# Local attention and feed-forward of a two-layer block: heads in two groups of four, 64-row score products, keys and values in alternating halves, new orders on four engines

### What does this kernel compute?

```
for l in range(2):                        # 8 heads of 64, windows of 128 rows
    q, k, v = split(shift_token(x) @ wqkv[l])      # shift: the right half of the
    q, k = rotary_xpos(l2norm(q) * qs, l2norm(k) * ksc)   # features comes from the row before
    sim = 8 * q @ [k_before, k].T         # 128 x 256 per head and window, masked
    x = x + (softmax(sim) @ [v_before, v]) @ wo[l]
    h = layer_norm(shift_token(x)) * lg + lb
    a, g = split(h @ w1[l] + b1[l])       # 256 -> 2 x 682
    x = x + (a * gelu(g)) @ w2[l] + b2[l]
out = x1 + gb * x
```

### What does the change do?

- `half`, `windows` and the `turn`s give way to `rounds`: each engine has one string of steps; the number behind a step is by how many units it lags. `X:0` is round n's unit of X, `Y:1` the unit of Y begun in the round before.
- Heads come in two groups, a (0 to 3) and b (4 to 7). Projections, squares, sums, rotary steps, powers, transposes, copies, scores and maxima are done by group: `ga` projects q and k of group a into one bank, `gb` those of b; `v` follows. A step with `_` is the first part of the step without.
- `qz` becomes `qT` without zeros: the scores are products over 64 rows, rows 0 to 63 for even heads and 64 to 127 for odd ones, and the two go to different banks (`score_place`).
- `kT` and `v` are written to the half `t % 2`, and the mask has the matching variant (`maskv`, three of them, loaded once); the copies of POOL go. ScalarE copies k too (`kca`, `kcb`).
- u1 is kept for both halves; the row from the window before comes by a product with `wrap` into the same bank (`E`), and layer norm reads the shifted half from PSUM. `ush` and `crow` go. ScalarE scales `hlT` of both streams.
- `w1`, gelu, product and `w2` go in three parts (`w10` to `w12`, `ge`, `ac`, `w20` to `w22`).
- `tab` has two buffers, loaded one window ahead. SP's order is otherwise the same.

```diff
+        UNITS = PAIRS * NT * LAYERS
+
+        def rounds(order, do):
+
+            steps = [(step[:-1], int(lag)) for step, lag in (word.split(":") for word in order.split())]
+            names = [word.split(":")[0][-1] for word in order.split()]
+            for n in range(-1, UNITS + 2):
+                for (step, lag), name in zip(steps, names):
+                    if 0 <= n - lag < UNITS:
+                        do(step, X if name == "X" else Y, n - lag)
+
+        def unit(n):
+
+            l, it = n % LAYERS, n // LAYERS
+            return l, it, it // NT, it % NT
+
+        def score_place(h):
+
+            return (2, 0)[h // 4] + h % 2, h // 2 % 2 * 2 * P, slice(h % 2 * LD, (h % 2 + 1) * LD)
+
+        P_BANK = (2, 3, 0, 1)
+        G_BANK = (3, 1, 0)
...
+            def tables(it):
+
+                if it > 1:
                     for w in S:
+                        for name in ("s_rope0", "s_rope1"):
+                            sp.wait_ge(w[name], (it - 1) * LAYERS * 4)
+                            sp.nop(nofuse=True)
+                sp.dma_start(tab[:, it % 2].rearrange("p l a d -> p (l a d)"),
+                             tab_d[it % NT]).then_inc(s_tab_in[it % 2], 16)
...
+                elif name in ("sa", "sb"):
+                    pe.wait_ge(w[f"s_qkT{g}"], n * 2 + 2)
+                    if g == 0:
                         pe.wait_ge(w["s_vev"], n + 1)
-                    for h in (2 * int(name[1]), 2 * int(name[1]) + 1):
-                        mm = pe.matmul(psum[:, bk + h // 2, (h % 2) * 2 * P:(h % 2 + 1) * 2 * P], w["qz"][:, h, :],
-                                       w["kT"][:, l, h // 2, :], start=True, stop=True)
-                    mm.then_inc(w["s_s_ps"], 1)
-                elif name == "p":
-                    for h in range(LH):
-                        if h % 2 == 0:
-                            pe.wait_ge(w["s_pn"], n * 4 + (h // 2 + 1))
...
+                elif name == "E":
+                    if t > 0:
+                        pe.wait_ge(w["s_pT"], n * 4 + 3)
+                        pe.matmul(psum[:, bk, 0:P], wrap[:], w["u1"][:, l, 1 - own, P:D], start=True, stop=False)
                 elif name == "sh":
                     pe.wait_ge(w["s_u1"], n + 1)
...
+                elif name in ("w10", "w11", "w12"):
+                    j = int(name[2])
+                    if j == 0:
                         pe.wait_ge(w["s_hlT"], n * 2 + 2)
-                    for m in range(2 * FC - 2) if name == "w1a" else range(2 * FC - 2, 2 * FC):
-                        cc, rows = m % FC, FW if m % FC < FC - 1 else FR
-                        col = (HID if m < FC else 0) + cc * FW
+                    for m, cc in enumerate((2 * j, 2 * j + 1) * 2):
+                        rows = FW if cc < FC - 1 else FR
+                        col = (HID if m < 2 else 0) + cc * FW
                         for k in range(DC):
-                            mm = pe.matmul(psum[0:rows, bk + 1 + m // 4, (m % 4) * P:(m % 4 + 1) * P],
+                            mm = pe.matmul(psum[0:rows, bk + G_BANK[j], m * P:(m + 1) * P],
...
+            pe.wait_ge(s_zero, 5)
+            rounds(("w10X:1 tqaY:1 w11X:1 tkaY:1 w12X:1 saY:1 w20X:1 tqbY:1 w21X:1 tkbY:1 w22X:1 uTX:0 sbY:1 gaX:0 p0Y:1 gb_X:0 "
+                    "p1Y:1 gbX:0 v_X:0 p2Y:1 vX:0 p3Y:1 tqaX:0 tkaX:0 oY:1 saX:0 wo_Y:1 woY:1 tqbX:0 EY:1 shY:1 tkbX:0 sbX:0 hY:1 "
+                    "p0X:0 w10Y:1 p1X:0 w11Y:1 p2X:0 w12Y:1 EX:0 w20Y:1 p3X:0 w21Y:1 oX:0 w22Y:1 wo_X:0 uTY:0 woX:0 gb_Y:0 shX:0 "
+                    "gbY:0 gaY:0 hX:0 v_Y:0 vY:0"), step_pe)
...
+                if name in ("sqa", "sqb"):
+                    act.wait_ge(w[f"s_qk{g}"], n + 1)
+                    act.activation(w["pT"][:].rearrange("p h k n -> p (h k n)")[:, g * INNER:(g + 1) * INNER],
+                                   psum[:, bk + g, :], ACT.Square).then_inc(w[f"s_sq{g}"], 1)
+                elif name == "vc":
+                    act.wait_ge(w["s_v_ps"], n + 1)
+                    act.activation(w["v"][:, l, own, :], psum[:, bk + 2, :], ACT.Copy).then_inc(w["s_vev"], 1)
+                elif name in ("qca", "qcb"):
+                    act.wait_ge(w[f"s_t_ps{g}"], n * 2 + 2)
+                    act.activation(w["qT"][:, 2 * g:2 * g + 2, :], psum[:, bk + g, 0:2 * P].rearrange("p (m q) -> p m q", q=P),
+                                   ACT.Copy).then_inc(w[f"s_qkT{g}"], 1)
+                elif name in ("kca", "kcb"):
+                    act.wait_ge(w[f"s_t_ps{g}"], n * 2 + 2)
+                    act.activation(w["kT"][:, l, 2 * g:2 * g + 2, own * P:(own + 1) * P],
+                                   psum[:, bk + g, 2 * P:4 * P].rearrange("p (m q) -> p m q", q=P), ACT.Copy) \
+                        .then_inc(w[f"s_qkT{g}"], 1)
+                elif name in ("e0", "e1", "e2", "e3"):
...
+            act.wait_ge(s_zero, 5)
+            rounds(("ge0X:1 ge1X:1 qcaY:1 kcaY:1 ge2X:1 e0Y:1 qcbY:1 kcbY:1 e1Y:1 sqaX:0 e2Y:1 e3Y:1 pc0Y:1 pc1Y:1 sqbX:0 pc2Y:1 "
+                    "pc3Y:1 qcaX:0 vcX:0 kcaX:0 ocY:1 e0X:0 qcbX:0 kcbX:0 e1X:0 hTY:1 e2X:0 pc0X:0 e3X:0 pc1X:0 ge0Y:1 pc2X:0 "
+                    "ge1Y:1 ge2Y:1 pc3X:0 ocX:0 sqbY:0 sqaY:0 hTX:0 vcY:0"), step_act)
...
+                elif name in ("m0", "m1"):
+                    g = int(name[1])
+                    if n == 0:
+                        dve.wait_ge(s_mask_in, 80)
+                    dve.wait_ge(w[f"s_rn{g}"], n * 4 + 4)
+                    dve.wait_ge(w[f"s_s_ps{g}"], n + 1)
+                    dve.nop(nofuse=True)
+                    for h in range(4 * g, 4 * g + 4):
+                        at, col, _ = score_place(h)
+                        q = g * LH + h % 4
+                        ins = dve.tensor_tensor_reduce(out=w["big"][:, h, :], in0=psum[:, bk + at, col:col + 2 * P],
+                                                       in1=maskv[:, 0 if t == 0 else 2 - own], scale=w["rn"][:, q:q + 1],
+                                                       scalar=-3.4e38, op0=ALU.add, op1=ALU.max, accum_out=w["mx"][:, h:h + 1])
+                    ins.then_inc(w[f"s_sm{g}"], 1)
+                    dve.wait_ge(w[f"s_sm{g}"], n * 2 + 1)
+                    dve.tensor_scalar(w["mx"][:, 4 * g:4 * g + 4], w["mx"][:, 4 * g:4 * g + 4], -1.0, None, ALU.mult) \
...
+                elif name == "u1":
                     dve.wait_ge(w["s_wo_ps"], n + 1)
-                    dve.tensor_tensor(w["u"][:], psum[:, bk + 1, 0:D], (w["u0"] if l == 0 else w["u"])[:], ALU.add) \
+                    dve.tensor_tensor(w["u1"][:, l, own, :], psum[:, bk + 3, 0:D], (w["u0"] if l == 0 else w["u"])[:], ALU.add) \
                         .then_inc(w["s_u1"], 1)
-                elif name == "C2":
+                elif name == "bnu":
                     dve.wait_ge(w["s_u1"], n + 1)
-                    dve.bn_stats(w["st"][:, 0, :], w["u"][:, 0:P]).then_inc(w["s_ln_ag"], 1)
-
-
+                    dve.bn_stats(w["st"][:, 0, :], w["u1"][:, l, own, 0:P]).then_inc(w["s_ln_ag"], 1)
+                elif name == "bns":
                     dve.wait_ge(w["s_sh_ps"], n + 1)
-                    dve.tensor_copy(w["ush"][:], psum[:, bk + 2, 0:P]).then_inc(w["s_sh"], 1)
-                    dve.wait_ge(w["s_sh"], n * 3 + 1)
-                    dve.tensor_copy(w["ush"][0:1, :], w["crow"][:, l]).then_inc(w["s_sh"], 1)
-                    dve.wait_ge(w["s_sh"], n * 3 + 2)
-                    dve.tensor_copy(w["crow"][:, l], zero[0:1, :] if is_window(t, NT - 1) else psum[0:1, bk + 2, 0:P]) \
...
+            dve.wait_ge(s_zero, 5)
+            rounds(("rsbY:1 rotbY:1 adbY:1 ac0X:1 knbY:1 ac1X:1 ac2X:1 finY:2 m0Y:1 ubX:1 u2X:1 d0Y:1 uTcX:0 d1Y:1 m1Y:1 rsaX:0 "
+                    "ssaX:0 d2Y:1 rotaX:0 d3Y:1 adaX:0 knaX:0 rotbX:0 ssbX:0 rsbX:0 adbX:0 m0X:0 u1Y:1 knbX:0 bnuY:1 bnsY:1 agY:1 "
+                    "d0X:0 hlY:1 m1X:0 d1X:0 d2X:0 finX:1 d3X:0 lnY:0 ubY:1 ac0Y:1 ac1Y:1 leY:0 ac2Y:1 u2Y:1 uTcY:0 u1X:0 bnuX:0 "
+                    "lnX:-1 bnsX:0 agX:0 hlX:0 ssaY:0 rsaY:0 rotaY:0 adaY:0 knaY:0 leX:-1 ssbY:0"), step_dve)
...
+                elif name in ("rka", "rkb", "rqa", "rqb"):
+
+                    a = 1 if name[1] == "k" else 0
+                    part = slice(g * LH + a * LH // 2, g * LH + (a + 1) * LH // 2)
+                    gp.wait_ge(w[f"s_ss{g}"], n + 1)
                     gp.nop(nofuse=True)
-                    gp.tensor_scalar(w["ss"][:], w["ss"][:], 1e-24, None, ALU.max).then_inc(w["s_rn"], 1)
-                    for half_h in (slice(LH, 2 * LH), slice(0, LH)):
-                        gp.wait_ge(w["s_rn"], n * 4 + 1)
-                        gp.nop(nofuse=True)
-                        gp.tensor_tensor(w["rn"][:, half_h], w["ss"][:, half_h], neghalf[:, 0:LH], ALU.pow).then_inc(w["s_rn"], 1)
-                    gp.wait_ge(w["s_rn"], n * 4 + 3)
+                    gp.tensor_scalar(w["ss"][:, part], w["ss"][:, part], 1e-24, 1.0 if a else 1.0 / LD, ALU.max, ALU.mult) \
...
```

(69 more changed lines are left out.)

586 lines of the change are left out of this document (189 added, 397 removed).

### What did one profiled run look like?

One profiled execution on the slowest core, in us unless ns is written; L12 is line 12 of the kernel. 1 busy time (PEld: TensorE's weight loads), 2 busy tenths in 40 slices (PEclk: granted clock), 3 DMA queues, 4 the chain that ended last, 5 costly groups with the idle time before them and its releaser, 6 DMA issues.

```text
span 5294.9 us, 83713 instructions
## 1 busy us (share of the span) xinstructions
PE 4984.7 (94%) x29772; PEld 3073.3 (58%) x29772; DVE 4059.0 (77%) x10911; ACT 2803.4 (53%) x5521; POOL 1137.2 (21%) x1469
## 2 busy tenths in 40 slices
...
GB/s 114 89 62 69 42 69 60 49 63 61 64 41 72 42 47 6 8 7 12 8 25 16 7 8 10 9 26 11 12 7 8 10 9 30 7 12 7 8 10 6
DMA packets 165058, 161.76 MB, mean 31 GB/s; under 512 B 26180, under 2 KB 157080, under 8 KB 164512
## 3 DMA queue, kind: packets, MB, share of 16 engines
...
## 4 chain that ended last, share of the span: by engine, by line
PE 56%; DVE 23%; ACT 7%; issue 6%; SPq 3%; DMA 3%; POOL 2%; POOLq 0%; DVEq 0%; ACTq 0%
PE psum L630 7%; PE psum L798 7%; PE psum L773 7%; PE psum L648 6%; PE psum L660 6%; PE psum L837 5%; PE psum L846 4%; DVE big_s L1353 4%; PE psum L821 4%; DVE mx L1150 3%; ACT big_s L996 2%; ACT pT_s L1019 2%; PE psum L613 2%; DMA stack<-parts_d 2%; PE psum L810 2%
## 5 line engine op out<-in xcount | busy, mean ns | idle before, releaser
L1150 DVE TENSOR_REDUCE mx<-psum 128x1 f32<-128x512 f32 x2048 | 1335.0, 686 | 317.6 <-PE psum L630 312.6
L935 ACT ACTIVATE pr<-psum 128x1024 f32<-128x1024 f32 x1024 | 1021.6, 1023 | 640.3 <-PE psum L648 629.2
L996 ACT ACTIVATE big_s<-big_s,mxl_s 128x256 f32<-128x256 f32 x1024 | 507.5, 496 | 621.8 <-DVE mxl_s L1361 621.8
L630 PE MATMUL psum<-stack 96*128 96x512 bf16 x2048 | 727.7, 389 | 67.3 <-DMA stack<-parts_d 25.0
L798 PE MATMUL psum<-wqkv_sb,uT_s 128*128 128x512 f32 x1536 | 748.3, 610 | 1.0 <-DVE uT_s L1314 1.0
L866 PEld LDWEIGHTS psum<-hlT_s,w_sb 128*114 128x114 f32 (+1 forms) x6144 | 683.9, 178 | 103.0 <-ACT hlT_s L1011 55.4
L866 PE MATMUL psum<-hlT_s,w_sb 128*114 128x128 f32 (+1 forms) x6144 | 715.8, 275 | 24.4 <-DVE hlT_s L1398 22.0
L630 PEld LDWEIGHTS psum<-stack 96*128 96x128 bf16 x2048 | 196.5, 96 | 754.4 <-DVE mx L1150 285.4
L648 PE MATMUL psum<-stack 99*128 99x512 bf16 x2048 | 614.4, 381 | 14.5 <-DMA stack<-mrow 13.6
L660 PE MATMUL psum<-pr,vg 128*32 128x512 f32 x4096 | 547.2, 606 | 0.4 <-ACT pr L935 0.4
L821 PE MATMUL psum<-kT_s,qz_s 128*128 128x256 f32 x2048 | 503.6, 384 | 6.0 <-DVE kT_s L1342 5.9
...
## 6 DMA issues: line engine op xcount, KB each, us to landing
...
```

Source lines behind the costliest of these rows:

```text
L630: pe.matmul(psum[:, to, :], stack[0:KS, g % 2, 0, u % 2, h, a * P:(a + 1) * P], stack[0:KS, g % 2, 1, kh, h, :], start=True, stop=True).th ...
L935: act.activation(pr[:, e % 2, 2 * pair:2 * pair + 2, :], psum[:, 2 * pair:2 * pair + 2, :], ACT.Exp, scale=DH ** -0.5).then_inc(s_exp, 1)
L996: ins = act.activation(w["big"][:, h, :], w["big"][:, h, :], ACT.Exp, bias=w["mx"][:, h:h + 1], accum_out=w["z"][:, h:h + 1])
L1150: dve.tensor_reduce(mx[:, u % 2, m, kh:kh + 1], psum[:, src, :], AX.X, ALU.max).then_inc(s_max, 1)
```

### What were the times without the change?

| | |
|---|---|
| median of 3 runs | 5294.77 us (5292.79 to 5297.17) |
| the profiled execution | 5297.09 us, span 5294.9 us, mean granted TensorE clock 0.985 |
| TensorE busy | 4984.7 us, 94% of the span |
| VectorE busy | 4059.0 us, 77% |
| ScalarE busy | 2803.4 us, 53% |
| POOL busy | 1137.2 us, 21% |

### What was predicted before the run?

TensorE's order was taken as the bound. Rounds at 49.9 us instead of 50.94 save 67 us, pair switches 24; 5297.1 - 91 - 2.3 (profiled run above median) = 5204 us, range 5110 to 5345.

### What happened to the run time?

The edit saved 2.3% of the run time.

The changed kernel takes 5171.52 us (median; 5168.58 to 5177.10), the kernel before 5293.78 beside it: ratio 0.977, 95% interval 0.9753 to 0.9787, 122 us less. The forecast was 5204, 91 us less. The profiled execution of after took 5168.58 us (span 5166.8), 128.5 less than that of before.

The account below looks back on a forecast made before the run.

Parts of the forecast that it names:

- rounds forecast at 67 us: All 64 rounds: mean 49.9 us per round against 50.94, 64 x 1.04 = 67 us less.
- Four heads in 1.3 us: TensorE's 64-row score products: four heads take 1.3 us, drain included, instead of 1.72; 2.6 per unit instead of 3.44.
- the first and the last run alone: Score products: one head's two records share a half, so of 8 the first and last don't overlap; 5 x 0.215 = 1.08.
- TensorE's own work, 46.56 per round: TensorE's work without waits: 23.28 us per unit after the change instead of 23.9, so 46.56 per round.
- The waits of even rounds, 2.79: TensorE's waits before shY, tkbX, sbX, w10Y and uTX: 2.79 us, making an even round 49.35.
- The waits of odd rounds, 3.84: TensorE waits 3.84 us, with VectorE later before uTX (0.94) and sbY (0.78), making an odd round 50.4.
- Pair switches, 24 us: Three switches to the next pair: waits for xs, 8.1 us each, taken as gone, 24 us in all.
- POOL "never late": POOL's powers, about 1.03 us each, 1.4 with the scaling, four times a unit, never delay the walked round.
- 1: Rival: score products overlap fully, 1.03 us per four heads, with shorter hand-overs; round 48.9, kernel 5141 us; chance 0.15.
- 2: Rival: VectorE becomes the bound through costlier half steps; at 0.2 us per half round 51.9, kernel 5332 us; chance 0.17.
- 3: Rival: 64-row products don't run beside each other, 2.06 us per four heads; round 52.9, kernel 5396 us; chance 0.10.
- 4: Rival: ScalarE's Identity between exps needs two more table loads per round; round 51.2, kernel 5286 us; chance 0.05.

Follow-up runs that it names:

- experiment 2: Changed kernel with every score product on rows 0 to 63 only, odd heads' own products left out: 5370.39 us, ratio 1.0152.
- experiment 7: Changed kernel with steps moved: all 5290.05 us; VectorE's and TensorE's only 5163.83; ScalarE's only (copies ahead of exp) 5406.39; all, two VectorE steps also ahead of reciprocals 5274.78.
- experiment 4: Kernel before with the 64-row score products alone, step orders, k and v copies and loads as before: 5317.61 us, ratio 1.0052.
- experiment 3: Changed kernel with score products over all 128 rows, each summing over two heads, so new orders without short products: 5316.65 us, ratio 1.0049.

### Why was the prediction right, and where it was off?

The direction, the bound and the two sources held: rounds forecast at 67 us and measured at 95 to 101, switches forecast at 24.

- **Four heads in 1.3 us: mis-sized.** Measured 1.06 to 1.07, the low bound of 0.86 with its drain, so 4 x 0.24 = 0.96 us per round, 61 us in all. The step that failed is "the first and the last run alone": in after the records start in pairs from the first on, and experiment 2 shows that this takes two halves. The drain is near the 0.17 of the earlier trace rows: 1.92 - 1.73 = 0.19, and 1.06 - 0.86 = 0.20 (0.86 is the half of 1.72). The Trainium skill ("TensorEngine Tiling (Array Packing)", Tiling Modes) has the array drained at a change of mode; these two numbers agree.
- **TensorE's own work, 46.56 per round: right but for the scores.** The prediction's waits run from where the next group could have started, so they are read from start to start: the distance to the group before, less what that group costs. In the round shown the waits sum to 3.79 of 49.45 us, which leaves 45.66 of own work; 46.56 less the 0.96 of the scores is 45.60.
- **The waits of even rounds, 2.79: right in place and size, but not complete.** `shY` 0.24 (walked as 0.30), `tkbX` 0.11 (0.12), `sbX` 0.97 (1.05), `w10Y` 0.62 (0.65), `uTX` 0.77 (0.67): 2.71 in all. The term put at nothing without a reason is the wait before `h`: 0.47 in Y and 0.49 in X, as `sh` to `h` is a chain of 3 us of its own that the walk did not see. `sbY` waits another 0.12.
- **The waits of odd rounds, 3.84: too long.** VectorE was to be a further 1.05 late. The next round, of this kind, takes 49.30 us for 50.4: `uTX` waits 0.70 (0.94) and `sbY` 0.59 (0.78), `hY` again 0.47, `hX` not at all; all waits together are 3.71.
- **The sum came near in part by luck.** Per round on average: scores -0.96, `h` +0.72, the other waits -0.29. That makes 49.4 of 49.9; without the wait that I missed it would have been 48.6.
- **Pair switches, 24 us: right.** Nothing waits for `xs`, and a load asked for late costs 11.9 each. That is more than the 8.1 of the earlier trace rows: the longest wait is 9.8 here and 8.0 there.
- **POOL "never late": right for the orders as they are, with little cover.** Two copies ahead of `rs` cost 30 us.
- **Rivals.** 1 had the price of the scores nearly right (1.03), but it too had no wait before `h`: 49.36, not 48.9. 2 fell: VectorE is busy 744 of 1000 us, less than before. 3 fell; experiment 2 shows what it would have cost, 5370 (I had 5396). 4 fell: the trace has 21 and 20 loads of the two tables between 3000 and 4000 us, two per round, all ahead of exp and gelu. The Trainium skill ("ScalarE: Activation LUTs", Table sets: the hidden batching unit) has identity in every set, and the trace agrees. What I did not ask is where the load stands; experiment 7 shows that this alone can cost more than the change gains.

What no term of mine held is that the two parts need each other. Products alone +26 us, orders alone +25 (the switches' gain included), together -122. In the old order most of the score time lay in two chains of other engines, the 4.66 us from `sh` to `h` and the 1.93 us ahead of `w2`, and took nothing off the round (experiment 4). In the new orders `sh` to `h` is 3.06, and 2.27 of 2.64 us of score time reach the round (experiment 3). My sum was made within the new orders and so came out right; by the same kind of sum I expected 5170 for the products alone, and they took 5318.

Left open: which of VectorE's prices made the odd rounds too long in the walk, how much of a switch's cost in before is clock and how much wait, and what the smaller parts of the change (`E`, ScalarE's copy of k, the masks and tables) cost or give by themselves, as no run takes them singly.
